# Seven PSUM banks given out in the order they come free, in place of two rings of three and one bank apart

### What is the reference?

```python
logits = jnp.einsum('bhqd,bhkd->bhqk', q, k) * scale
causal = jnp.tril(jnp.ones((q_len, q_len), dtype=bool))
logits = jnp.where(causal[None, None], logits, jnp.finfo(logits.dtype).min)
attn = jax.nn.softmax(logits, axis=-1)
out = jnp.einsum('bhqk,bhkd->bhqd', attn, v)
```

### Which lines change?

`Plan` now also gives out banks. The tiles `st`, `sm` and `sum` become one tile `shared` of seven banks; each use takes the bank that the model says is left first, and the instruction waits for the semaphore of that bank's last reader. At most five uses of maxima and four of logits may be open. Seven constants of the model's policy differ too: `LEAD`, `ENOUGH`, and the pairs of `FIRST`, `RESERVE` and `HUNGER`.

```diff
-RING = 3
+BANKS_SHARED = 7
+SHARE = {"max": 5, "logits": 4}
...
-    LOAD, ENTER, LEAVE, AFTER, DRAIN, WAKE, SEEN, LEAD = 105, 92, 145, 105, 148, 50, 50, 0.5
+    LOAD, ENTER, LEAVE, AFTER, DRAIN, WAKE, SEEN, LEAD = 105, 92, 145, 105, 148, 50, 50, 0.46
...
-    ENOUGH = 2
-    FIRST = {"max": -1000, "logits": 0}
-    RESERVE = {"max": 1000, "logits": 1600}
-    HUNGER = {"max": 1200, "logits": 1400}
+    ENOUGH = 4
+    FIRST = {"max": -1600, "logits": 0}
+    RESERVE = {"max": 650, "logits": 1200}
+    HUNGER = {"max": 1900, "logits": 1550}
...
+    def first_bank(self):
+
+        return min(range(BANKS_SHARED), key=lambda at: (self.bank_time(at), at))
+
+    def give_bank(self, use, left):
+
+        at = self.first_bank()
+        self.bank_of[use], self.freed_by[use] = at, self.bank_left[at]
+        self.bank_left[at] = left
...
+    def ready_time(self, kind, ahead=0):
+
+        time = self.ready(self.needs(kind, ahead))
+        if time is None or (kind == "value" and not self.opens_sums(ahead)):
+            return time
+        bank = self.bank_time(self.first_bank())
+        return None if bank == float("inf") else max(time, bank)
...
-            need = [("bank", *divmod(k - RING, N_USES))] if k >= RING else []
+            need = [("bank", *divmod(k - SHARE["max"], N_USES))] if k >= SHARE["max"] else []
...
-        st = s.ps("st", [P, RING, BANK])
-        sm = s.ps("sm", [P, RING, BANK])
+        shared = s.ps("shared", [P, BANKS_SHARED, BANK])
         o_ps = s.ps("o", [P, BANK])
-        sum_ps = s.ps("sum", [P, BANK])
...
+        def wait_for_bank(pe, *use):
+
+            if model.freed_by[use] is None:
+                return
+            kind, g, n = model.freed_by[use]
+            if kind == "exp":
+                pe.wait_ge(p_ok, NB * g + n + 1)
+            elif kind == "lower":
+                pe.wait_ge(ol_ok, CH * g + n + 1)
+            elif ORDER[n][0] == "turn":
+                pe.wait_ge(turn_used, CH * g + count("turn", n + 1))
+            else:
+                pe.wait_ge(piece_used, N_PIECES * g + count("piece", n + 1))
...
-                mm = pe.matmul(st[:, at, :], keys, q_st[u][0:KROWS, c, h0, :],
+                mm = pe.matmul(to, keys, q_st[u][0:KROWS, c, h0, :],
```

More of the change, by code:

```diff
@@ L547 @@
 N_PIECES = sum(use[0] != "turn" for use in ORDER)
-assert N_USES % RING == 0
 def count(kind, n):
@@ L671, in __init__ @@
         self.at = {"max": 0, "logits": 0, "value": 0}
+        self.bank_left = [None] * BANKS_SHARED
+        self.bank_of, self.freed_by = {}, {}
         self.ends = {"max": GROUPS * N_USES, "logits": GROUPS * NB, "value": N_EVENTS}
@@ L720, in serve, with bank_time, opens_sums @@
             self.finish(work, start + seen - self.SEEN + self.LATENCY.get(e, {}).get(work[0], 0))
+    def bank_time(self, at):
+        left = self.bank_left[at]
+        return 0.0 if left is None else self.done.get(left, float("inf"))
+    def first_bank(self):
[4 more added lines that the diff above has]
+        self.bank_left[at] = left
+    def opens_sums(self, ahead=0):
+        g, e = self.event(ahead)
+        what, t = sums_of(g).events[e]
+        return what == "sum" and t == sums_of(g).chunk_sums[STEPS[t][0]][0]
+    def ready_time(self, kind, ahead=0):
[4 more added lines that the diff above has]
+        return None if bank == float("inf") else max(time, bank)
     def needs(self, kind, ahead=0):
@@ L735, in needs @@
             t, (_, c, j, _, _) = BANKS[b]
-            return ([("exp", *divmod(k - RING, NB))] if k >= RING else []) + ([("maxima", g, c)] if j == 0 else [])
+            return ([("exp", *divmod(k - SHARE["logits"], NB))] if k >= SHARE["logits"] else []) + (
+                [("maxima", g, c)] if j == 0 else [])
         g, e = self.event(ahead)
@@ L744, in needs @@
         added = [x for x in sums.adds if sums.added[x] == t]
-        return ([("add", g, added[-1])] if added else []) + (
-            [("lower", *chunk_before)] if t == sums.chunk_sums[c][0] and g + c else [])
+        return [("add", g, added[-1])] if added else []
     def event(self, ahead=0):
@@ L757, in in_hand @@
         while n < self.ENOUGH and self.at["value"] + n < self.ends["value"]:
-            done = self.ready(self.needs("value", n))
+            done = self.ready_time("value", n)
             if done is None or done > time:
@@ L770, in choose @@
             if self.at[kind] < self.ends[kind]:
-                time = self.ready(self.needs(kind))
+                time = self.ready_time(kind)
                 if time is not None:
@@ L792, in run @@
             if n == 0:
-                start = max(start, max(self.ready(self.needs(kind)), self.last_start) + self.LOAD)
+                start = max(start, max(self.ready_time(kind), self.last_start) + self.LOAD)
             late = self.AFTER if self.values and not values else 0
@@ L807, in issue @@
                 end, c = self.run(kind, [60]), use[1]
+                self.give_bank(("max", g, n), ("bank", g, n))
                 self.finish(("turned", g, c), end)
@@ L824, in issue @@
             cols = per * (BANK - q_from(t) - P) if what == "rest" else BANK
-            self.finish(("logits", g, b), self.run(kind, [full(cols)] * (1 + (what == "diagonal"))))
+            end = self.run(kind, [full(cols)] * (1 + (what == "diagonal")))
+            self.give_bank(("logits", g, b), ("exp", g, b))
+            self.finish(("logits", g, b), end)
             slot = divmod(NS * g + t - NP, NS)
@@ L842, in issue @@
             c, n = STEPS[t][0], CH * g + STEPS[t][0]
-            self.finish(("value", g, e), self.run(kind, [1.667 * (BANK - q_from(t))], True))
+            end = self.run(kind, [1.667 * (BANK - q_from(t))], True)
+            if self.opens_sums():
+                self.give_bank(("sums", g, c), ("lower", g, c))
+            self.finish(("value", g, e), end)
             if what == "weigh" and t in LAST:
@@ L859, in issue, with in_order @@
         self.at[kind] += 1
+def in_order(work):
+    steps = ("columns", "invert", "rows")
+    pieces = [(g, n) for kind, g, n in work if kind == "bank" and ORDER[n][0] != "turn"]
+    sums = [(g, c, steps.index(kind)) for kind, g, c in work if kind in steps]
+    halves = [[(g, c) for kind, g, c in work if kind == step] for step in ("norm", "lower")]
+    return all(x == sorted(x) for x in (pieces, sums, *halves))
 def attention(nc, q_s, k_s, v_s, ident_d, mask_d, o_s):
@@ L911, in attention, with bank @@
         o_out = [s.sem("o_out0"), s.sem("o_out1")]
-        plan = Plan().orders
+        model = Plan()
+        plan = model.orders
+        assert in_order(plan["dve"])
+        def bank(*use):
+            return shared[:, model.bank_of[use], :]
+        def wait_for_bank(pe, *use):
[10 more added lines that the diff above has]
+                pe.wait_ge(piece_used, N_PIECES * g + count("piece", n + 1))
         block = ctx.enter_context(nc.Block())
@@ L1001, in take_high @@
                 act.wait_ge(sm_ok, N_USES * g + n + 1)
-                act.activation(m_hi[:, c % 2, :], sm[0:GQ * PER, n % RING, 0:P], ACT.Copy).then_inc(m_hi_ok, 1)
+                act.activation(m_hi[:, c % 2, :], bank("max", g, n)[0:GQ * PER, 0:P], ACT.Copy).then_inc(m_hi_ok, 1)
             def exponential(g, b):
@@ L1008, in exponential @@
                     out = probs[:, place(g, t), :, q0:q0 + P]
-                    src = st[:, b % RING, :].rearrange("p (h q) -> p h q", h=GQ)
+                    src = bank("logits", g, b).rearrange("p (h q) -> p h q", h=GQ)
                 elif kind == "rest":
                     out = probs[:, place(g, t), h:h + per, q0 + P:BANK]
-                    src = st[:, b % RING, 0:per * (BANK - q0 - P)].rearrange("p (h q) -> p h q", h=per)
+                    src = bank("logits", g, b)[:, 0:per * (BANK - q0 - P)].rearrange("p (h q) -> p h q", h=per)
                 else:
-                    out, src = probs[:, place(g, t), h, :], st[:, b % RING, :]
+                    out, src = probs[:, place(g, t), h, :], bank("logits", g, b)
                 act.wait_ge(st_ok, NB * g + b + 1)
@@ L1031, in upper @@
                 wait_after_start(act, o_out[c % 2], 32 * (CH // 2 * g + c // 2))
-                act.activation(o_hi[:, c % 2, :], sum_ps[:], ACT.Copy).then_inc(oh_ok, 1)
+                act.activation(o_hi[:, c % 2, :], bank("sums", g, c), ACT.Copy).then_inc(oh_ok, 1)
             for kind, g, n in plan["act"]:
@@ L1050, in use_bank @@
             def use_bank(g, n):
[L1052 to L1061, removed]
+                u, use, to = g % 2, ORDER[n], bank("max", g, n)
+                wait_for_bank(pe, "max", g, n)
                 if use[0] == "turn":
@@ L1064, in use_bank @@
                     pe.wait_ge(stage_ok, KTILES * g + PER * (c + 1))
-                    mm = pe.transpose(sm[:, at, 0:P], stage[:, c % 2, :], ident[:])
+                    mm = pe.transpose(to[:, 0:P], stage[:, c % 2, :], ident[:])
                     mm.then_inc(sm_ok, 1)
```

(36 more changed lines are left out.)

### What does the profiler show before the change?

The page is one execution under the profiler, slowest core; times in us unless marked ns, Lnnn a source line. Parts: engine busy times, 40 slices in busy tenths (PEclk is TensorE's granted clock), DMA queues, the critical chain, the costliest instruction groups (busy, mean ns, idle before and its releaser), DMA issues. The chain is left out here.

```text
span 3418.1 us, 56486 instructions
## 1 busy us (share of the span) xinstructions
PE 3319.6 (97%) x21040; PEld 2425.0 (71%) x21040; DVE 2087.6 (61%) x3883; ACT 1380.5 (40%) x2650; POOL 2109.9 (62%) x771
## 2 busy tenths in 40 slices
PE   6999998999997999999999999999999999979999
PEld 6999998999996555555555655555555555538887
DVE  5566664222225887877878878788787888811111
ACT  2111112000001566666666666666666666650000
POOL 3455453111111788998999989899898989940000
PEclk9999999999997999999999999999999999989999
DMA  7777774344445130331233033123213303026655
GB/s 246 260 242 231 240 233 162 135 147 147 147 147 96 38 69 17 72 69 38 46 69 67 16 69 75 22 61 69 45 38 69 69 14 75 20 99 197 195 189 168
DMA packets 328611, 376.82 MB, mean 110 GB/s; under 512 B 64608, under 2 KB 243168, under 8 KB 326368
## 3 DMA queue, kind: packets, MB, share of 16 engines
q1 hardware_dynamic: 327984, 374.00, 39.6%
q10 hardware_dynamic: 432, 0.26, 0.0%
HBM read 226.27 MB, written 146.83 MB: 109 GB/s over the span
## 5 line engine op out<-in xcount | busy, mean ns | idle before, releaser
L990 POOL TENSOR_TENSOR p_probs<-p_probs 128x2048 f32<-128x2048 f32 (+3 forms) x474 | 1754.0, 3708 | 228.1 <-PE p_o L1115 175.2
L1172 DVE TENSOR_REDUCE p_mx<-p_sm 128x1 f32<-128x512 f32 (+3 forms) x2240 | 1364.6, 665 | 238.9 <-PE p_sm L1074 208.7
L1019 ACT ACTIVATE p_probs<-p_st 128x512 f32<-128x512 f32 (+1 forms) x2240 | 1168.2, 589 | 545.5 <-PE p_st L1098 328.5
L1074 PE MATMUL p_sm<-p_k_st,p_q_st 96*128 96x512 f32 x1536 | 619.3, 428 | 2.1 <-DVE p_mx L1172 1.1
L1098 PE MATMUL p_st<-p_q_st,p_k_st 98*128 98x512 f32 x1536 | 587.9, 414 | 6.8 <-ACT p_probs L1019 6.7
L1115 PE MATMUL p_o<-p_probs,p_v_st 128*32 128x512 f32 (+3 forms) x5120 | 547.9, 534 | 0.0
L1074 PEld LDWEIGHTS p_sm<-p_k_st,p_q_st 96*128 96x128 f32 x1536 | 287.4, 191 | 241.3 <-DVE p_mx L1172 151.1
L372 PE MATMUL p_qk<-p_xt_hi,p_w_hi 128*128 128x256 f32 x1280 | 358.9, 280 | 40.0 <-DVE p_xt_lo L451 35.4
L1098 PEld LDWEIGHTS p_st<-p_q_st,p_k_st 98*128 98x128 f32 x1536 | 287.3, 191 | 131.9 <-ACT p_probs L1019 64.9
L373 PE MATMUL p_qk<-p_xt_lo,p_w_hi 128*128 128x256 f32 x1280 | 358.2, 280 | 0.0
L374 PE MATMUL p_qk<-p_xt_hi,p_w_lo 128*128 128x256 f32 x1280 | 358.2, 280 | 0.0
(11 more groups left out here) (97 smaller groups left out, 4200.2 us busy)
## 6 DMA issues: line engine op xcount, KB each, us to landing
p_q_st<-q_halves SPq DMA_DIRECT2D x384, 128.0 KB, 4.5
p_x<-in_L_attn_hidden_states SPq DMA_DIRECT2D x64, 512.0 KB, 4.1
p_xt<-in_x_cols SPq DMA_DIRECT2D x16, 1024.0 KB, 8.0
xt_halves<-p_xt_hi SPq DMA_DIRECT2D x32, 512.0 KB, 4.9
xt_halves<-p_xt_lo SPq DMA_DIRECT2D x32, 512.0 KB, 6.1
q_halves<-p_f_hi SPq DMA_DIRECT2D x64, 256.0 KB, 2.8
q_halves<-p_f_lo SPq DMA_DIRECT2D x64, 256.0 KB, 2.6
p_xt_hi<-xt_halves SPq DMA_DIRECT2D x32, 512.0 KB, 3.7
```

The lines of the kernel that those rows point to most:

```text
L990: pool.tensor_tensor(total, total, probs[:, place(g, t), :, q0:BANK], ALU.add).then_inc(add_ok, 1)
L1019: act.activation(out, src, ACT.Exp, scale=SM_SCALE).then_inc(p_ok, 1)
L1074: mm = pe.matmul(sm[:, at, :], queries(h0), k_st[u][0:MROW, x * BANK:(x + 1) * BANK], start=True, stop=True)
L1172: dve.tensor_reduce(out, src, AX.X, ALU.max).then_inc(piece_used, 1)
```

### How fast was the old version?

| what | before |
|---|---|
| median of three runs | 3419.23 us (3418.1 to 3420.92) |
| profiled execution, its span | 3419.92 us, 3418.1 us |
| TensorE, VectorE, ScalarE, GpSimd busy over the span | 3319.6, 2087.6, 1380.5, 2109.9 us |
| value products (line 1115, tile `o`) | 5120 records, 547.9 us busy |
| GpSimd's adds (line 990) | 474, 1754.0 us busy, 228.1 us idle before them |
| visits that start between 2000 and 2040 us, by the list of TensorE's instructions | 7, with 13 events |

### What was expected?

The prediction took TensorE to bound attention. Its one saving, 160 fewer visits to the value products times 0.32 us, 51 us, led from about 3420 us to a forecast of 3368 us, range 3345 to 3402.

### What happened to the run time?

The edit saved 1.2% of the run time.

The changed kernel took 3379.39 us (median of four runs, 3376.65 to 3383.45) against 3420.07 us for the kernel before on the same chip: a ratio of 0.9882, 95% interval 0.9865 to 0.9899. That is 40.7 us less. The profiled execution after has a span of 3375.3 us, 42.8 less than the one before.

The account below looks back on a forecast made before the run.

Parts of the forecast that it names:

- 51 us from fewer visits: In attention on TensorE: 160 fewer visits to the value products, times 0.32 us each, save 51 us.
- TensorE sets the pace: In attention TensorE is busy 399.05 of 400 us, against 362.98 on GpSimd and 318.38 on VectorE.
- longer visits would make GpSimd wait more for the values: In attention GpSimd, at 91%, has room, but longer visits make its adds wait for values, which may take some gain back.
- A visit to the value products costs 0.32 us: On TensorE around a lone float32 event: 0.10 + 0.12 + 0.10, about 0.32 us lost at every visit.
- Some 160 visits fewer: Over attention's 1,900 us: 330 to 350 visits become some 170 to 190 with seven shared banks and four events asked for.
- visits are forced: In attention lone visits to the value products look forced: both rings were full and nothing else could be issued.
- waits for a bank only on the slower side: TensorE waits for late banks at 180 visits, 0.53 us each: 95 added, 51 saved, about 3463 us; slower by over 0.2%: 0.07.
- five open maxima as a cushion: Slack in ScalarE and VectorE and five open maxima cushion TensorE's waits for late banks, making the slower end unlikely.

### Why was the prediction right, and where its reason was not?

The forecast was 3368 us (3345 to 3402), faster; measured were 3379.39. The direction and the range hold, but the reason given does not carry them: the one term of its sum, 51 us from fewer visits, came to some 8, and waits that the sum left out gave nearly the whole gain (37.8 of 40.7 us with not one visit fewer). That the time fell into the range all the same is luck.

**TensorE sets the pace: right.** From 1350 to 2800 us it was busy for 1446 of 1450 us before and 1450 after, the count of its products is the same, and the time came out of the distances between their starts. That longer visits would make GpSimd wait more for the values did not come about: visits grew little (2.7 events on average in place of 2.4), and its wait for them fell from 104.7 to 91.6 us in that stretch.

**A visit to the value products costs 0.32 us: right, within about a tenth.** Taking each distance against the usual one for such a product, the visits of one group cost 5.7 to 6.0 us for 20 visits before and 5.3 to 5.5 us for 18 after, by what is taken as usual: 0.28 to 0.31 each.

**Some 160 visits fewer: wrong, and this is the step that failed.** The forecast took seven banks and the constant `ENOUGH` (four events in hand where two were asked) for longer visits. The instruction list after has 302 visits where the one before has 330; 62 of them have one event, 121 before. The plan makes 302 with `ENOUGH` at 2 as well. The constant says when a visit may start by choice, and in the plan after none of the 302 starts by choice: by the model's clock neither maxima nor logits could be issued as early as the value event at any of the starts (before, 267 of the 330 starts were of this kind). The forecast was right that visits are forced; more banks did not make them less so. So the term was 28 times 0.30, 8 us, and not 51.

**What took its place: the wait for a bank.** The main cause of the 40.7 us is that a product of maxima or logits no longer waits for the reader of its own ring, three uses back, but for the reader of whichever of the seven banks was left first by the plan. With only this changed (old depth of three and three, old constants, TensorE's order the same but for one sum at the very end) the kernel took 3383.66 us, 37.8 less than before. With the same banks in the same order, but the wait for the use three back put in again, it took 3429.94 us: the gain was gone. Letting maxima and logits share six banks, the sums apart, gave 3390.33 us, so most of it comes from the two kinds lending each other banks, the rest from the bank that the sums leave idle. In the trace it is a small number of short waits: of 9,169 distances between TensorE's starts over twelve groups, 193 shrank when the banks alone were changed, by 0.11 us each and 21.6 together; with the wait for three back put in again only 4.7 of the 21.6 us remained. In one of these places of the kernel before a logits product started at 1974.88 us, after an exponential that ended at 1974.82, though VectorE had left a bank of the maxima at 1974.51.

The forecast did not price these waits on the faster side. It spoke of full rings only where a lone visit followed, and of waits for a bank only on the slower side (95 us, if a bank named by a model came free late). On the chip it went the other way. The order was made for three and three open uses, and in the rings each product needs exactly the reader that the plan counts on, so a reader that is late stops TensorE; a bank left earlier takes that lateness up. The lateness can be seen: by the clock of the model in `Plan` the twelve groups take 1427.5 us, on the chip they took 1455.3 before and 1434.4 with the banks alone, so 21 of the 28 us that the chip lost against the plan came back. What makes the single readers late stays open.

**Depth and constants: next to nothing in sum.** The forecast counted on five open maxima as a cushion. Seven banks with five and four open but the old constants took 3392.79 us, the new constants with the old rings 3440.80, both together 3379.39, the banks alone (three and three open, old constants) 3383.66. The last two cannot be told apart by their intervals (0.9865 to 0.9899 and 0.9870 to 0.9903). Their traces differ: the full change is 7.1 us faster in the first group (133.8 against 140.9), and some 4 us slower over the next fourteen (1677.5 against 1673.5).

**Not the number of banks.** The Trainium skill's page "Perfetto Trace Analysis" says under "Optimization Strategy" that the same gap coming back on the engine that should be full can mean that PSUM does not hold enough for the next tile. Here it was half so: the gaps were waits for banks, but with all eight banks in use before and after, and no more uses open than before, the banks alone brought 37.8 us back. What stood in the way was not the number of banks but that each was bound to one kind of result.

### What carries over to other kernels?

Where several kinds of results go through PSUM in an order that is fixed when the kernel is built, try giving the banks out of one pool, the one left first to the next use, whatever its kind, and wait for that bank's last reader alone. In this kernel it was worth 1.1% with the order of the work unchanged: a wait for a fixed place in a ring stopped TensorE for some 0.1 us at a time, while another bank stood free. When an engine is busy all the time by the profile, count its instructions in a stretch of fixed length before and after, and if the order is the same, compare the distances one by one. To find what a mixed change does, first run it with the order of the work kept as it was.

### What did the runs show of the chip?

At the start of attention the waits may cost twice, since the clock fell there too. From 1085 to 1150 us the granted clock of TensorE was 0.86 before, 0.89 with the banks given out from one pool and nothing else changed, 0.86 again with the rings' waits put back on those banks, and 1.00 after the full change, with 307, 326, 307 and 359 products started; VectorE was busy for 54.42 of the 65 us before and 63.42 after. Before, the clock fell back to the lower of its two levels (1.2 in place of 2.4 GHz) twice after its first rise. What TensorE did ahead of the first fall, in the list of its instructions before:

```profile
1093.47 2.29 PE L1074 MATMUL p_sm<-p_k_st,p_q_st 96*128 96x512 f32 x4
1095.93 1.40 PE L1074 MATMUL p_sm<-p_k_st,p_q_st 96*128 96x512 f32 x2 [0.17 <-DVE p_mx L1172]
```

and the stretch that followed (its length, then busy us and instructions of TensorE, its weight loads, VectorE, ScalarE and GpSimd, granted clock, DMA share, GB/s):

```profile
1096.30:1106.60 10.30, 10.08 (x24) 6.64 (x24) 8.91 (x17) 2.54 (x5) 2.48 (x2) 0.50 0.57 88
```

Only maxima were issued, and they came at VectorE's pace, some 0.6 us apart in place of 0.23; then the clock stood at half for 10.3 us, with 24 products. After the full change it stayed up once it had risen. That took the banks and the constants together. The stretch with the banks alone, with the full change but the old `FIRST` (-1000 in place of -1600), and with the new constants on the old rings:

```profile
1085.00:1150.00 65.00, 61.82 (x326) 36.23 (x324) 56.46 (x104) 29.74 (x56) 37.23 (x12) 0.89 0.39 65
1085.00:1150.00 65.00, 63.17 (x318) 37.16 (x317) 56.16 (x103) 28.71 (x54) 34.80 (x11) 0.87 0.43 66
1085.00:1150.00 65.00, 63.28 (x305) 37.65 (x304) 54.42 (x98) 28.39 (x55) 32.27 (x10) 0.86 0.42 66
```

In the middle of the stage (1350 to 2800 us) it was 1.00 in all kernels. The page "TensorE: Matmul & The Clock Gate" of the Trainium skill describes under "A second HAM failure mode: psum-queue depth-cycling" a kernel in which short pauses between groups of products, as it cycles through PSUM banks, let the clock swing; the trace here agrees for the first group (0.86 against 1.00), but not for the middle, where the pauses before were short and the clock kept 1.00. That the clock and not the waits themselves gave the 11.9 us of the first group was not run apart.

In the twelve middle groups a transposition of 128 columns took 0.03 us from its start to the next start in nearly every place after the change, and up to 0.55 us before, where the next product waited for a bank.
